# Q and K stacks turned by DMA transposes in an attention and quantised FFN kernel

**Profile.** The page is one execution under the profiler, slowest core; times in us unless marked ns, Lnnn a source line. Parts: engine busy times, 40 slices in busy tenths (PEclk is TensorE's granted clock), DMA queues, the critical chain, the costliest instruction groups (busy, mean ns, idle before and its releaser), DMA issues.

```text
span 213.7 us, 8037 instructions
## 1 busy us (share of the span) xinstructions
PE 179.5 (84%) x3110; PEld 126.1 (59%) x3112; DVE 166.9 (78%) x350; ACT 177.3 (83%) x375; POOL 137.2 (64%) x300
## 2 busy tenths in 40 slices
PE   4789899999999999999999999999987966513751
PEld 1447677677777777776777777777663422103640
DVE  3299986978878787787877879778663699996894
ACT  3659799999999999999999999999556999925950
POOL 7463566869788898876858668584332566520882
PEclk9999999999999999999999999999999999975785
DMA  3533334300000000000000000000000000000165
GB/s 109 139 111 110 104 104 126 102 3 0 3 5 3 3 3 5 5 2 3 3 3 3 3 5 3 0 5 5 3 3 0 2 0 0 0 0 3 59 184 151
DMA packets 14165, 7.34 MB, mean 34 GB/s; under 512 B 1008, under 2 KB 14128, under 8 KB 14128
## 3 DMA queue, kind: packets, MB, share of 16 engines
q1 hardware_dynamic: 14128, 6.84, 11.3%
HBM read 4.74 MB, written 2.10 MB: 32 GB/s over the span
## 4 chain that ended last, share of the span: by engine, by line
PE 54%; DVE 18%; ACT 12%; issue 9%; DMA 3%; SPq 2%; POOL 1%; another core or an unknown queue 0%; ACTq 0%; DVEq 0%; POOLq 0%
PE psum L648 14%; PE psum L620 14%; PE psum L611 13%; DVE neg_max L821 10%; PE psum L579 4%; ACT ctx_sb L523 4%; ACT hi L546 4%; PE psum L658 3%; PE psum L585 3%; DMA clips<-in_L_ffn_clip_down_dram 2%; DVE ffn L942 1%; DVE h L909 1%; ACT xi L510 1%; ACT up_sb L532 1%; DVE hq L933 1%
## 5 line engine op out<-in xcount | busy, mean ns | idle before, releaser
L821 DVE TENSOR_REDUCE neg_max<-psum 128x4 bf16<-128x512 f32 x128 | 87.2, 688 | 27.9 <-PE psum L620 27.8
L449 ACT ACTIVATE probs<-psum 128x512 f32<-128x512 f32 x128 | 77.4, 608 | 9.3 <-PE psum L625 9.2
L611 PE MATMUL psum<-ident_b,neg_max 128*128 128x128 bf16 x512 | 50.0, 220 | 5.7 <-DVE neg_max L821 4.8
L620 PE MATMUL psum<-k_stack,q_stack 32*128 32x128 f16 x512 | 49.8, 217 | 0.8 <-ACT q_stack L472 0.8
L625 PE MATMUL psum<-q_stack,k_stack 32*128 32x128 f16 x512 | 50.2, 217 | 0.0
L611 PEld LDWEIGHTS psum<-ident_b,neg_max 128*128 128x128 bf16 x512 | 31.8, 97 | 21.6 <-DVE neg_max L821 17.2
L386 POOL TENSOR_TENSOR q_parts<-q_norm,q_parts 128x256 f16<-128x256 f32 x32 | 21.3, 667 | 24.6 <-ACT q_parts L477 24.6
L620 PEld LDWEIGHTS psum<-k_stack,q_stack 32*128 32x128 f16 x512 | 28.1, 93 | 14.0 <-ACT k_stack L470 0.9
L648 PE MATMUL psum<-probs,v_pad 128*32 128x128 f32 x1024 | 34.6, 276 | 0.0
L625 PEld LDWEIGHTS psum<-q_stack,k_stack 32*128 32x128 f16 x512 | 28.3, 93 | 0.2
L648 PEld LDWEIGHTS psum<-probs,v_pad 128*32 128x32 f32 x1024 | 26.0, 109 | 3.4 <-issue 0.2
(11 more groups left out here) (93 smaller groups left out, 312.3 us busy)
## 6 DMA issues: line engine op xcount, KB each, us to landing
x_sb<-in_x_dram SPq DMA_DIRECT2D x16, 128.0 KB, 2.2
ctx_sb<-in_ctx_dram SPq DMA_DIRECT2D x16, 128.0 KB, 2.2
out_dram<-x SPq DMA_DIRECT2D x8, 256.0 KB, 2.3
w_dn<-in_L_ffn_w_down_dram SPq DMA_DIRECT2D x1, 176.0 KB, 2.3
w_gu<-in_L_ffn_w_gate_dram SPq DMA_DIRECT2D x1, 128.0 KB, 2.4
w_gu<-in_L_ffn_w_up_dram SPq DMA_DIRECT2D x1, 128.0 KB, 2.2
w_gu<-in_L_ffn_w_gate_dram SPq DMA_DIRECT2D x1, 48.0 KB, 2.2
w_gu<-in_L_ffn_w_up_dram SPq DMA_DIRECT2D x1, 48.0 KB, 2.3
```

Of the source, the lines that this page charges most:

```text
L449: act.activation(probs[:, pb, (g + 2) % NG, :], col_scores[g % 2], ACT.Exp, scale=SCALE).then_inc(exped, 1)
L611: pe.matmul(bank[:, t * S:(t + 1) * S], neg_max[:, gs, t:t + 1].to_broadcast([P, P]), ident_b[:, :], start=(t == 0), stop=False, skip_grou ...
L620: return pe.matmul(row_scores[g % 2][:, t * S:(t + 1) * S], q_stack[group, p, t, :], k_stack[group, p, t, :], start=True, stop=True)
L821: dve.tensor_reduce(neg_max[:, g, :], row_scores[g % 2].rearrange("q (t k) -> q t k", t=NT), AX.X, ALU.max, negate=True).then_inc(maxed, 1)
```

**Timings so far.**

- median of three runs: 215.82 us
- the profiled execution: 215.53 us
- its span in the trace: 213.7 us
- TensorE busy: 179.5 us (84%)
- ScalarE busy: 177.3 us (83%)
- VectorE busy: 166.9 us (78%)
- GpSimd busy: 137.2 us (64%)
- chain that ended last: TensorE, VectorE, ScalarE: 54%, 18%, 12%

**Reference program.**

```python
q, k, v = heads(layernorm(x)), heads(ctx), heads(ctx)      # 16 heads of 8
x = x + softmax(q @ k.T / sqrt(8)) @ v
xq = act_fake_quant(layernorm(x), clip_x)
h = act_fake_quant(silu(xq @ wq(w_gate).T) * (xq @ wq(w_up).T), clip_down)
out = x + h @ wq(w_down).T

def act_fake_quant(x, clip):
    scale = sigmoid(clip) * max(abs(x)) / 127               # over all of x
    return clip_to(round(x / scale), -128, 127) * scale
```

**Modification.** The stacks are no longer made by TensorE and ScalarE. SyncE issues two DMA transposes per batch, which write the stacks from the parts into SBUF; there are five stacks and four parts of each kind, and the parts are made three batches ahead in place of two. Loads of x and ctx are issued between the transposes, three pairs ahead, and the seven loads of weights and clips one per batch from the fifth batch on. VectorE prepares the weights in one slot per batch from batch 8 on (rounding by a conversion to int16, so two slots fewer), and their transposes and copies move from the fourth step to the step behind the last batch. Warming matmuls are added at the start and ahead of the second spreading of a maximum.

```diff
+    STACKS = 5
+    PBUF = 4
+    LOADS = 4
...
+        def wait_load(eng, here, j):
+
+            eng.wait_ge(here[j % LOADS], 16 * (j // LOADS + 1))
+
+        def wait_stack(eng, stacked, n):
+
+            if n >= 0:
+                eng.wait_ge(stacked[n % STACKS], 16 * (n // STACKS + 1))
+
+        LEAD, LAG = 3, 4
...
+        WEIGHTS = 8
...
-        WARM = {-2: (8, 0, 0, 0), 0: (0, 0, 5, 4), 1: (2, 2, 0, 0)}
-        SCALE_WARM, QUANT_WARM = 16, 4
+        WARM = {-2: (8, 0, 0, 0), -1: (12, 0, 0, 0), 0: (0, 2, 5, 4), 1: (2, 2, 1, 1)}
+        SCALE_WARM, QUANT_WARM, SPREAD_WARM = 16, 4, 18
...
+                wait(sp, x_in[j % LOADS], 16 * (j // LOADS))
+                sp.dma_start(x_sb[:, pair, :], x_dram[:, pair, :]).then_inc(x_in[j % LOADS], 16)
+                wait(sp, ctx_here[j % LOADS], 16 * (j // LOADS))
+                sp.dma_start(ctx_sb[:, pair, :], ctx_dram[:, pair, :]).then_inc(ctx_here[j % LOADS], 16)
...
+            def turn(a):
+
+                wait(sp, col_scored, NG * (a - STACKS + 1))
+                sp.wait_ge(k_lo, a + 1)
+                sp.dma_start_transpose(k_stack[:, a % STACKS, :, :],
+                                       k_parts[:, a % PBUF].rearrange("t h m d -> t (h m d)")).then_inc(k_stacked[a % STACKS], 16)
+                sp.wait_ge(q_lo, a + 1)
+                sp.dma_start_transpose(q_stack[:, a % STACKS, :, :],
+                                       q_parts[:, a % PBUF].rearrange("t h m d -> t (h m d)")).then_inc(q_stacked[a % STACKS], 16)
+
+            for j in range(LOADS - 1):
+                load(j)
+            for a in range(NB):
+                turn(a)
+                if a % 2 == 1 and a // 2 + LOADS - 1 < NB // 2:
+                    load(a // 2 + LOADS - 1)
+                if a >= 4:
+                    load_weights(a - 4)
...
                     pool.tensor_tensor(
-                        k_parts[:, pa].rearrange("t h (m n) d -> t h m n d", n=2)[:, :, :, 1, :],
+                        k_parts[:, a % PBUF].rearrange("t h (m n) d -> t h m n d", n=2)[:, :, :, 1, :],
                         ctx_sb[:, a, :].rearrange("t (h d) -> t h d", d=DK).unsqueeze(2).to_broadcast([P, NH, 2, DK]),
-                        k_parts[:, pa].rearrange("t h (m n) d -> t h m n d", n=2)[:, :, :, 0, :],
+                        k_parts[:, a % PBUF].rearrange("t h (m n) d -> t h m n d", n=2)[:, :, :, 0, :],
                         ALU.subtract).then_inc(k_lo, 1)
...
-                    act.wait_ge(ctx_here, 16 * (ja + 1))
-                    wait(act, k_turned, a - 1)
+                    wait_load(act, ctx_here, ja)
+                    wait_stack(act, k_stacked, a - PBUF)
...
+                        k_parts[:, a % PBUF].rearrange("t h (m n) d -> t h m n d", n=2)[:, :, :, 0, :],
...
                 exponential(1)
-                if exists(j1, p1, NB):
-                    act.wait_ge(k_turned, n1 + 1)
-                    wait(act, col_scored, NG * (n1 - 1))
-                    act.activation(k_stack[:, p1].rearrange("r t s -> r (t s)"), k_turn, ACT.Copy).then_inc(k_stacked, 1)
-                    act.wait_ge(q_turned, n1 + 1)
-                    act.activation(q_stack[:, p1].rearrange("r t s -> r (t s)"), q_turn, ACT.Copy).then_inc(q_stacked, 1)
...
-                    wait(act, q_turned, a - 1)
+                    wait_stack(act, q_stacked, a - PBUF)
...
-                if is_batch(j, p, 3):
+                if is_batch(j, p, NB):
 
...
-                pe.wait_ge(gu_prep, 6)
-                pe.wait_ge(q_stacked, 5)
+                pe.wait_ge(maxed, NG * NB)
+                pe.wait_ge(gu_prep, 5)
...
-            def turn(j, p):
-                n = number(j, p)
-                if exists(j, p, NB):
-                    if is_batch(j, p, 5):
-                        pe.wait_ge(w_ready, 4)
-                    pe.wait_ge(k_lo, n + 1)
-                    wait(pe, k_stacked, n)
-                    for t in range(NT):
-                        mm = pe.transpose(k_turn[:, t * S:(t + 1) * S], k_parts[:, p, NG * t:NG * (t + 1)].rearrange(
-                            "t g m d -> t (g m d)"), ident_h[:, :])
...
-                    wait(pe, q_stacked, n)
-                    for t in range(NT):
-                        mm = pe.transpose(q_turn[:, t * S:(t + 1) * S], q_parts[:, p, NG * t:NG * (t + 1)].rearrange(
-                            "t g m d -> t (g m d)"), ident_h[:, :])
-                    mm.then_inc(q_turned, 1)
...
                     if rows_now:
                         if g == 0:
-                            pe.wait_ge(k_stacked, b + 1)
-                            pe.wait_ge(q_stacked, b + 1)
+                            wait_stack(pe, k_stacked, b)
+                            wait_stack(pe, q_stacked, b)
...
-                        return pe.matmul(row_scores[g % 2][:, t * S:(t + 1) * S], q_stack[group, p, t, :],
-                                         k_stack[group, p, t, :], start=True, stop=True)
+                        return pe.matmul(row_scores[g % 2][:, t * S:(t + 1) * S], q_stack[group, b % STACKS, t, :],
+                                         k_stack[group, b % STACKS, t, :], start=True, stop=True)
...
-                    if g == 1:
-                        turn(j1, p1)
...
-                if is_batch(j, p, 3):
+                if is_batch(j, p, NB):
                     turn_weights()
...
-            pe.wait_ge(k_stacked, NB)
-            pe.wait_ge(q_stacked, NB)
+            pe.wait_ge(maxed, NG * NB)
+            pe.wait_ge(exped, NG * NB)
+            pe.wait_ge(w_ready, 4)
             for n in range(AHEAD):
                 turn_x(n)
...
+            pe.wait_ge(x_int, NBLK)
+            warm(SPREAD_WARM, x_turn[0])
             spread_max(1)
...
-            def prepare_weights(b, g):
-
-
-                slot = NG * b + g
+            def prepare_weights(slot):
+
...
-                        ins = dve.tensor_scalar(gu_round[:, u, c, :], w_gu[:, u, c, :], gu_inv[:, u, c:c + 1], ROUND,
-                                                ALU.mult, ALU.add)
+                        ins = dve.tensor_scalar(gu_round[:, u, c, :], w_gu[:, u, c, :], gu_inv[:, u, c:c + 1], None,
+                                                ALU.mult)
...
-                    dve.tensor_scalar(gu_int[:, :, :, :], gu_round[:, :, :, :], ROUND, QMAX, ALU.subtract,
-                                      ALU.min).then_inc(gu_prep, 1)
+                    dve.tensor_scalar(gu_q[:, :, :, :], gu_round[:, :, :, :], QMAX, QMIN, ALU.min,
+                                      ALU.max).then_inc(gu_prep, 1)
...
             def step(j, p):
                 b = number(j, p)
-                ja, pa = later(j, p, 2)
+                ja, pa = later(j, p, LEAD)
...
-                    if isinstance(j, int) and 0 <= b < 4:
-                        prepare_weights(b, g)
+                    if g == NG - 1:
+                        prepare_weights(b - WEIGHTS)
```

More of the change, by code:

```diff
@@ L103, in xattn_ffn_kernel @@
         q_norm = sb("q_norm", [P, 2, D], F32)
[L104 to L107, removed]
+        q_parts = sb("q_parts", [P, PBUF, NH, PARTS, DK], F16)
+        k_parts = sb("k_parts", [P, PBUF, NH, PARTS, DK], F16)
+        q_stack = sb("q_stack", [P, STACKS, NT, S], F16)
+        k_stack = sb("k_stack", [P, STACKS, NT, S], F16)
         v_pad = sb("v_pad", [P, 2, NH, VW], F32)
@@ L125, in xattn_ffn_kernel @@
         gu_inv = sb("gu_inv", [P, 2, NCH], F32)
-        gu_round = sb("gu_round", [P, 2, NCH, D], F32)
-        gu_int = sb("gu_int", [P, 2, NCH, D], BF16)
+        gu_round = sb("gu_round", [P, 2, NCH, D], I16)
         gu_q = sb("gu_q", [P, 2, NCH, D], BF16)
@@ L132, in xattn_ffn_kernel @@
         dn_inv = sb("dn_inv", [P, 1], F32)
-        dn_round = sb("dn_round", [P, I], F32)
-        dn_int = sb("dn_int", [P, I], BF16)
+        dn_round = sb("dn_round", [P, I], I16)
         dn_q = sb("dn_q", [P, I], BF16)
@@ L154, in xattn_ffn_kernel @@
         psum = stack.enter_context(nc.psum_tensor("psum", [P, 8, 512], F32))
-        q_turn = psum[:, 0, :].bitcast(F16)[:, 0:NT * S]
-        k_turn = psum[:, 1, :].bitcast(F16)[:, 0:NT * S]
         row_scores = [psum[:, 2 + n, :] for n in range(2)]
@@ L168, in xattn_ffn_kernel @@
         down_tail = psum[:, 4, :]
-        x_in = sem("x_in")
-        ctx_here = sem("ctx_here")
+        x_in = [sem(f"x_in{n}") for n in range(LOADS)]
+        ctx_here = [sem(f"ctx_here{n}") for n in range(LOADS)]
         w_in = sem("w_in")
@@ L194, in xattn_ffn_kernel @@
         v_padded = sem("v_padded")
[L195 to L198, removed]
+        q_stacked = [sem(f"q_stacked{n}") for n in range(STACKS)]
+        k_stacked = [sem(f"k_stacked{n}") for n in range(STACKS)]
         row_scored = sem("row_scored")
@@ L254, in wait @@
                 eng.wait_ge(semaphore, count)
-        LEAD, LAG = 2, 4
+        def wait_load(eng, here, j):
[4 more added lines that the diff above has]
+        LEAD, LAG = 3, 4
         FILL = 8
```

(96 more changed lines are left out.)

**Effect.** Slower: a run takes 0.74% more time than it did.

The kernel after takes 218.61 us, the median of 21 runs (216.52 to 226.17), against 215.82 us before. The ratio to before is 1.0074, 95% interval 1.0055 to 1.0093: 0.7% slower, where 205.5 us was forecast. This ratio compares fast runs alone and leaves out the seven slowest of the 21, so it is smaller than the 1.3% between the two medians. The profiled execution took 222.11 us, more than the median; its granted clock averages 0.938, against 0.958 to 0.967 in the six executions of 216.52 to 216.76 us.

A forecast was written before the change was run, and what follows sets the result against it. The prediction took TensorE to bound the steady part and summed 215.8 - 13 + 2 + 1 + 1 - 1 = 205.8 us. It predicted 205.5 us, range 198 to 217.

The forecast's parts named there:

- an early stall on the weight loads disappears: Early in the kernel, a stall on the weight loads was to go, about 1 us less.
- 0.42 us less in each of 31 batches: In the attention batches, removing the stacks' transposes from TensorE was to save 0.42 us over 31 batches, 13 us.
- The 4.10 us a batch: Steady attention batch, 4.52 us before: estimated at 4.10, as TensorE would need 3.97 and some waits for row maxima return.
- VectorE at 3.7 us a batch: VectorE's work in a steady attention batch was to stay at 3.7 us, so the gain couldn't go much below 4.0.
- the preparation at 1 us in all: Weight preparation, falling on a fuller VectorE, was to add about 1 us.
- ScalarE's relief: In each batch, two ScalarE copies of 0.61 to 0.62 us go: 1.24 us less, leaving ScalarE near 3.1.
- The transposes and copies of the weights behind the last batch: After the last batch's products, an estimated 0.9 us of transposes and 1.5 of copies; about 2 us lengthen the end.
- The later first stacks: At the start, the first stacks arrive through a DMA, about 1 us more.
- The rival: DMA queue limits each batch: two transposes at 2.42 us each, 4.84 us a batch, about 228 us; slower given 0.20.

**Why the prediction was wrong.**

The forecast was 205.5 us, faster (its terms add up to 205.8); measured were 218.61 us, and by the ratio of 1.0074 the kernel is 0.7% slower than before.

The main cause is a wait that the change put into the attention. VectorE now begins to prepare the weights in batch 8, but the last of the seven loads of weights and clips goes out only at 49.31 us, behind two transposes in SyncE's full queue. VectorE waits 2.78 us for it, TensorE gets no row maxima and is idle for 3.23 us, and its clock falls to 1.2 GHz. In the traced execution the half clock lasts from 53 to 70 us, and the four batches there take 26.28 us in place of 18.08. With the preparation begun four batches later and nothing else altered the kernel takes 213.68 us, 1.0% faster than before; with the loads two batches earlier, and the preparation where the change has it, 213.34 us, 1.0% faster by the ratio. In both the clock stays at 1.00 from 46 to 80 us. By these ratios the wait costs 3.7 to 3.8 us, by the medians 4.9 to 5.3. In the traced execution, with its long half clock, the four batches lost 8.2 us against before, and 7.6 against the kernel with the earlier loads, which takes 18.66 us for them.

- The step that failed first: "an early stall on the weight loads disappears (about 1 us less)". It did not disappear, it moved. Before, VectorE waited 1.36 us for the same load ahead of its first step on the weights, at 10.08 us. The early batches did become quick (the first three output copies stand 4.11 us apart, 5.00 and 5.79 before), but the same wait stood in batch 8 with 2.78 us, and TensorE's clock fell behind it. The loads at one per batch looked spread out; their last one has to be set beside the first use, and VectorE asked for it 0.56 us after it was issued. The load that came last was a clip, which the first step on the weights does not read; a wait for the weights alone was not tried.
- A mis-sized term: 0.42 us less in each of 31 batches, 13 us. With the wait removed by earlier loads, the first to the 31st output copy take 132.41 us against 137.00 before: 4.6 us. The 4.10 us a batch that was forecast was met, with 4.11, only in the batches ahead of the second layernorm. Later a batch takes 4.33 us, as ScalarE does y, that layernorm's output (0.48 us), and the output copy before the exponential that frees TensorE's bank of column scores; with y moved behind that exponential the last batches, where nothing else holds them, took 4.11. Over 27 batches these 0.22 us make an estimated 6 us. In the ten batches in which VectorE works on the weights a batch takes 4.6 us on average, 2.4 to 2.7 us more together than at 4.33; the forecast put VectorE at 3.7 us a batch and the preparation at 1 us in all. In those batches it was busy up to 19.41 us in 20. That VectorE holds them is argued from this and not shown, as GpSimd's clearing of the padding falls into several of the same batches. With the preparation begun later, y moved did not lower the total (213.49 us against 213.68), so these sizes do not simply add.
- ScalarE's relief was put at 1.24 us a batch, the length of two copies, and is 0.8. Before, the copies and the exponential behind them start 0.48 us apart, so each of these lengths of 0.6 us overlaps the next:

```profile
98.51 0.61 ACT L470 ACTIVATE k_stack<-psum 128x512 f16<-128x512 f16 x1
98.99 0.62 ACT L472 ACTIVATE q_stack<-psum 128x512 f16<-128x512 f16 x1
99.47 0.64 ACT L449 ACTIVATE probs<-psum 128x512 f32<-128x512 f32 x1
```

- The transposes and copies of the weights behind the last batch, forecast at 2 us on the end, cost 1.55 (3.71 us from the 31st to the last output copy, 2.16 before). They stand in front of the last output copy on ScalarE, in order of time in the changed kernel:

```profile
162.57 0.81 ACT L518 ACTIVATE gu_wT<-psum 128x768 bf16<-128x768 bf16 x1 [0.18 <-PE psum L586]
...
163.69 0.28 ACT L523 ACTIVATE dn_row<-psum 128x128 f32<-128x128 f32 x1
163.85 0.40 ACT L489 ACTIVATE o_sb<-psum 128x256 f32<-128x256 f32 x1
```

- The later first stacks, forecast at 1 us, cost 0.7 to 1.5 us at the first output copy (19.27 to 20.04 us in the five traces with y in its old place, against 18.56). This holds the added warming matmuls and the stall that left the early batches as well; no run separates them.
- The rival, that the rate of the DMA transposes sets the batch, did not come about: a transpose is mostly issued in 1.19 to 1.27 us (2.76 at most) and lands in a median of 2.5, two of them overlap, and TensorE does not wait for a stack in the changed kernel. The Trainium skill, "Advanced Engine Details and Errata", section "X-Bar Transpose (TRN2)", says that such transposes are as fast as regular DMAs; the trace agrees on the time to landing, with 2.5 us beside 2.6 and 2.8 for the plain loads of the same 128 KB. To issue, a transpose takes longer than a plain load, which mostly takes 0.45 to 0.60 us. The queue mattered in another way: while the weights were loaded SyncE was full, with no pause over 0.12 us from 18.41 to 53.91 us, and a small load near the end of this came too late.

The account for the kernel with the loads two batches earlier, span against span: 0.76 us later at the first output copy, 4.59 less up to the 31st, 1.55 more to the last, 0.3 less behind it; 2.6 us less in all, from 213.7 to 211.1.

**What to carry to other kernels.**

When loads are interleaved into a queue that other work fills, find the issue time of the last one and set it beside the first instruction that waits for it; here a wait of 2.8 us on the engine that feeds TensorE cost the clock as well. Count what each wait needs, too: a semaphore shared by seven loads made the first step wait for one that it does not read. Work taken off the bounding engine is worth its time only until the order on another engine binds: list for each buffer what its reader does ahead of it, and count again in the batches where an extra task runs. A share of 78% busy over the span says nothing about the batches in which an extra task all but fills that engine.

**What the runs showed of the hardware.**

In the changed kernel a DMA transpose of 128 x 512 float16 mostly keeps SyncE's queue for 1.19 to 1.27 us, where a plain load of 128 KB mostly takes 0.45 to 0.60; a load issued behind transposes took 1.85 us at 43.80. And the granted clock, once down, stayed at 0.50 through 15.00 us in which TensorE was busy all the time, while in the kernel with the preparation from batch 12 and y moved, after TensorE had been busy only 0.17 us of one microsecond, it was down for about 3 us:

```profile
62.00:63.00 1.00, 0.17 (x4) 0.20 (x4) 1.00 (x2) 1.00 (x4) 0.67 (x1) 1.00 0.53 149
...
64.00:65.00 1.00, 1.00 (x19) 0.73 (x20) 1.00 (x4) 0.88 (x3) 0.84 (x5) 0.50 0.49 95
...
68.00:69.00 1.00, 0.85 (x20) 0.52 (x16) 1.00 (x2) 1.00 (x4) 0.92 (x4) 1.00 0.65 131
```

Why the one stretch was five times as long as the other stays open.
